# A decoder layer's attention loop with its body laid out anew: work moved between iterations on all five queues

**Trace summary.** One profiled execution on the slowest core, in us unless ns is written; L12 is line 12 of the kernel. 1 busy time (PEld: TensorE's weight loads), 2 busy tenths in 40 slices (PEclk: granted clock), 3 DMA queues, 4 the chain that ended last, 5 costly groups with the idle time before them and its releaser, 6 DMA issues. The chain is left out here.

```text
span 2689.4 us, 58457 instructions
## 1 busy us (share of the span) xinstructions
PE 2531.5 (94%) x19514; PEld 1794.1 (67%) x19514; DVE 2032.4 (76%) x3601; ACT 1252.4 (47%) x1934; POOL 808.3 (30%) x1339
## 2 busy tenths in 40 slices
PE   4999999999999999999999988999999999998999
PEld 3777777777777777777777764444444434447888
DVE  4776677767776777677767766888899999997665
ACT  2343434343434343434343434777688854443333
POOL 2443334333333333333333331222255520000000
PEclk9999999999999999999999997999999999999999
DMA  3011011101110111011101103777689889899997
GB/s 91 26 38 38 29 34 38 38 29 34 38 38 29 34 38 38 29 34 38 38 29 34 38 22 135 266 266 266 222 289 290 287 283 322 303 306 350 331 335 256
DMA packets 169865, 361.39 MB, mean 134 GB/s; under 512 B 22315, under 2 KB 62827, under 8 KB 169835
## 3 DMA queue, kind: packets, MB, share of 16 engines
q1 hardware_dynamic: 144139, 290.75, 32.8%
q10 hardware_dynamic: 25696, 70.27, 6.6%
HBM read 184.79 MB, written 176.16 MB: 134 GB/s over the span
## 5 line engine op out<-in xcount | busy, mean ns | idle before, releaser
L1677 PE MATMUL ps<-R,wh 128*128 (+1 forms) x2304 | 697.6, 381 | 7.3 <-DVE R L1370 4.2
L1677 PE MATMUL ps<-R,wl 128*128 (+1 forms) x1152 | 438.4, 381 | 0.0
L1677 PEld LDWEIGHTS ps<-R,wh 128*128 128x128 f16 x2304 | 226.0, 98 | 300.7 <-issue 20.8
L1752 PE MATMUL ps<-wh,R 128*128 128x256 f16 x1536 | 253.0, 273 | 3.7 <-DVE R L1532 3.7
L1030 PEld LDWEIGHTS ps<-V,expT 128*128 128x128 f32 x2048 | 252.1, 193 | 0.4 <-ACT expT L738 0.4
L1030 PE MATMUL ps<-V,expT 128*128 128x34 f32 x2048 | 252.2, 268 | 0.1
L347 POOL TENSOR_TENSOR ve<-mv,epst 128x2 f32<-128x2 f32 x192 | 43.9, 229 | 652.3 <-DVE mv L476 652.3
L571 DVE TENSOR_REDUCE mtile<-ps 128x16 bf16<-128x1280 f32 x128 | 190.2, 1486 | 49.2 <-PE ps L854 49.2
L738 ACT ACTIVATE expT<-ps 128x512 f32<-128x512 f32 x320 | 176.9, 601 | 100.2 <-PE ps L864 73.9
L1752 PE MATMUL ps<-wl,R 128*128 128x256 f16 x768 | 210.0, 273 | 0.0
L1677 PEld LDWEIGHTS ps<-R,wl 128*128 128x128 f16 x1152 | 113.1, 98 | 129.5 <-issue 1.7
(11 more groups left out here) (232 smaller groups left out, 5712.5 us busy)
## 6 DMA issues: line engine op xcount, KB each, us to landing
gate_scratch<-gs ACTq DMA_DIRECT2D x96, 512.0 KB, 3.0
product_scratch<-gs SPq DMA_DIRECT2D x96, 512.0 KB, 4.1
R<-product_scratch SPq DMA_DIRECT2D x96, 512.0 KB, 6.5
gf<-gate_scratch SPq DMA_DIRECT2D x48, 512.0 KB, 4.6
gs<-gate_scratch SPq DMA_DIRECT2D x48, 512.0 KB, 4.7
level_scratch<-gz SPq DMA_DIRECT2D x96, 256.0 KB, 3.1
xf<-level_scratch SPq DMA_DIRECT2D x96, 256.0 KB, 3.4
xin<-in_x SPq DMA_DIRECT2D x64, 256.0 KB, 2.6
```

The lines of the kernel that those rows point to most:

```text
L1677: last = te.matmul(o, lhs[:, w, col:col + P], tokens(n, k, part), start=(k == 0 and q == 0), stop=(k == KC - 1 and q == 2))
L1752: last = te.matmul(o, lhs[par][:, c0:c0 + P], rhs[:, 2, w0:w0 + D], start=(k == 0 and q == 0), stop=(k == FT - 1 and q == 2))
```

**Timings so far.**

- time before, median of 3: 2694.32 us (2693.64 to 2694.54)
- the profiled execution's own time; its span: 2691.15 us; 2689.4 us
- granted TensorE clock, mean: 0.982
- busy, TensorE / weight load / VectorE / ScalarE / GpSimd: 94% / 67% / 76% / 47% / 30%
- attention phase, 75 to 1595 us: busy TensorE / VectorE / ScalarE / GpSimd: 1443 / 1068 / 607 / 576 us

**Computes.**

```python
x = x + linear_attention(layernorm(x)) @ Wout + bout      # relu(q), relu(k); out = q (k^T v) / (q sum k + eps)
x = x + softmax(q k^T / 4, masked) v @ Wo                 # q from layernorm(x); k, v from ctx (64 x 77 x 192)
x = x + quantised_ffn(layernorm(x))                       # 4-bit block weights, 16-bit activations with global maxima
```

**Change tried.** The queues of the attention loop are put into a new order, PSUM banks are given out anew, and one body more stands ahead of the loop (-2). TensorE does the key and value products and the sums of sequence b + 2, the query projection and the output projection of cross attention one body earlier than before. GpSimd's one function for the pair keys is cut into score keys (with a semaphore of their own) and exact keys, and its bias sum stands ahead of the steps of the norms. VectorE's steps become functions and are ordered anew; the masked sums now are made for b + 2 at the end of the body. The loads of x and ctx are for b + 3. In the diff below, the new bodies of VectorE, ScalarE and TensorE are shown by their new lines; the old bodies stand in the listing above.

```diff
         def bodies(eng, body):
 
 
-            body(-1, 1, -1)
-            body(0, 0, 0)
-            body(1, 1, 0)
-            with eng.Fori(1, NB // 2 - 1) as i:
+            for b in (-2, -1, 0, 1):
+                body(b, b % 2, b // 2)
+            with eng.Fori(1, NB // 2 - 2) as i:
                 body(i * 2, 0, i)
                 body(i * 2 + 1, 1, i)
-            body(NB - 2, 0, NB // 2 - 1)
-            body(NB - 1, 1, NB // 2 - 1)
-            body(NB, 0, NB // 2)
+            for b in range(NB - 4, NB + 1):
+                body(b, b % 2, b // 2)
 
...
+        def upto(n):
+
+            return min(n, NB) if isinstance(n, int) else n
+
+        CHUNKS = (1, 2, 0, 3, 4)
+
+        def exps_until(b, c):
+
+            return NCH5 * b + CHUNKS.index(c) + 1
...
             def body(b, par, h):
-                if there(b + 2) and not (isinstance(b, int) and b < 0):
-                    load_x(b + 2, par)
                 if there(b - 1):
                     sp.wait_ge(v_x2, b)
                     sp.dma_start(x2_d[b - 1], x2[1 - par][:].rearrange("p t d -> p (t d)")).then_inc(st_x2[1 - par], 16)
+                if there(b + 3) and not only(b, -2):
+                    load_ctx(b + 3, 1 - par)
+                    load_x(b + 3, 1 - par)
+                if there(b - 1):
                     store_xn(b - 1, 1 - par)
-                if there(b + 2) and not (isinstance(b, int) and b < 0):
-                    load_ctx(b + 2, par)
...
-            def keys(b, par):
+            half = A2[:, None, :, None]
+
+            def score_keys(b, par):
                 gp.wait_ge(v_kT, b + 1)
                 ge(gp, p_sT, 2 * (b - 1))
                 pool.tensor_tensor(kh[:], kTm[:], one[:, :, None].broadcast_to([P, 2, JP]), ALU.mult).then_inc(g_k, 1)
                 gp.wait_ge(g_k, 2 * b + 1)
+                pool.tensor_tensor(KS[par][:], kh[:, :, None, :].broadcast_to([P, 2, 2, JP]), half.broadcast_to([P, 2, 2, JP]),
+                                   ALU.mult).then_inc(g_ks, 1)
+
+            def exact_keys(b, par):
                 pool.tensor_tensor(kl[:], kTm[:], kh[:], ALU.subtract).then_inc(g_k, 1)
-                half = A2[:, None, :, None]
-                pool.tensor_tensor(KS[par][:], kh[:, :, None, :].broadcast_to([P, 2, 2, JP]), half.broadcast_to([P, 2, 2, JP]), ALU.mult)
-                gp.wait_ge(g_k, 2 * b + 2)
                 for part, k in enumerate((kh, kl)):
+                    if part:
+                        gp.wait_ge(g_k, 2 * b + 2)
                     pool.tensor_tensor(K1[par][part][:], k[:, :, None, 0:JA].broadcast_to([P, 2, 2, JA]),
                                        half.broadcast_to([P, 2, 2, JA]), ALU.mult)
                     last = pool.tensor_tensor(K2[par][part][:], k[:, :, None, JA:JP].broadcast_to([P, 2, HG, JB]),
...
-                if there(b - 1):
-                    ln_scale(2, b - 1)
-                    gp.wait_ge(v_xn[2], b)
-                if there(b + 1):
-                    add_bias(b + 1, 1 - par, nth(h, par, 1))
-                    ones_columns(b + 1, 1 - par)
-                    keys(b + 1, 1 - par)
-                if there(b + 2):
-                    ln_scale(0, b + 2)
+                if there(b + 2) and not only(b, -2):
                     if only(b, 0):
                         gp.wait_ge(a_mk, 3)
                     picks(b + 2, par)
                 if there(b + 1):
+                    add_bias(b + 1, 1 - par, nth(h, par, 1))
+                    score_keys(b + 1, 1 - par)
+                    ones_columns(b + 1, 1 - par)
+                if there(b - 1):
+                    ln_scale(2, b - 1)
+                if there(b + 1):
+                    exact_keys(b + 1, 1 - par)
                     ln_scale(1, b + 1)
+                if there(b + 3):
+                    ln_scale(0, b + 3)
...
                 s, t_ = there(b + 1), there(b)
                 if t_:
+                    maxima(b, 0)
+                if only(b, NB - 1):
+                    dve.wait_ge(p_smx, 1)
+                    vec.tensor_reduce(smt[:], ps[0:3, 2, 0:P], AX.X, ALU.max).then_inc(v_smx, 1)
+                if there(b + 2) and not only(b, -2):
+                    normalise(0, b + 2, xin[par], xn1)
+                if t_:
+                    maxima(b, 1)
+                if s:
+                    masked_keys(b + 1)
+                    linear_attention(b + 1)
+                if only(b, 0):
+                    spread_levels(2)
+                if only(b, 1):
+                    round_levels(2)
+                if only(b, NB - 4):
+                    spread_levels(1)
+                if only(b, NB - 3):
+                    round_levels(1)
+                if only(b, NB - 2):
+                    spread_levels(0)
                 if there(b - 1):
                     dve.wait_ge(v_x2, b)
                     stats(2, b - 1, x2[1 - par])
                     aggregate(2, b - 1)
                 if only(b, NB):
                     low_weights(1)
+                if s:
+                    dve.wait_ge(a_oT, b + 2)
+                    low(0, oT, VUP, v_oTl)
+                if only(b, NB - 1):
+                    round_levels(0)
+                    dve.wait_ge(p_smx, 2)
+                    vec.tensor_copy(smx[:], ps[:, 2, P:P + 3]).then_inc(v_smx, 1)
+                    dve.wait_ge(v_smx, 2)
+                    vec.tensor_scalar(wscale[:], smx[:], 1.0 / WTOP, None, ALU.mult)
+                    step(vec.reciprocal(rsm[:], smx[:]))
                 if there(b - 1):
                     normalise(2, b - 1, x2[1 - par], xn3)
+                if only(b, NB - 1):
+                    for w in range(3):
+                        scale_levels(w)
+                if s:
+                    first_residual(b + 1, 1 - par)
+                    small_values(b + 1, 1 - par)
+                    aggregate(1, b + 1)
+                if there(b + 2) and not only(b, -2):
+                    dve.wait_ge(a_xn[0], b + 3)
+                    low(3, xn1T, NUP, v_xl[0])
+                if s:
+                    normalise(1, b + 1, x1[1 - par], xn2)
                 if only(b, -1):
+                    block_scales(2)
                 if t_:
+                    cross_attention(b)
+                if only(b, NB - 1):
+                    low_weights(0)
+                if there(b + 3):
+                    dve.wait_ge(ld_x[1 - par], 16 * nth(h, par, 3))
+                    stats(0, b + 3, xin[1 - par])
                 if s:
+                    dve.wait_ge(a_xn[1], b + 2)
+                    low(6, xn2T, NUP, v_xl[1])
                 if there(b - 1):
                     dve.wait_ge(v_xn[2], b)
                     vec.tensor_reduce(at_batch(xmax, b - 1), xn3[:], AX.XY, ALU.max, apply_absolute_value=True)
                 if t_:
                     dve.wait_ge(a_o2T, b + 1)
+                    low(7, o2T, VUP, v_o2Tl)
+                if there(b + 3):
+                    aggregate(0, b + 3)
+                if only(b, -2):
+                    block_scales(0)
+                    block_scales(1)
+                if s:
+                    dve.wait_ge(a_q2, b + 2)
+                    vec.scalar_tensor_tensor(out=q2T[1][:].rearrange("p k n -> p (k n)"), in0=ps[:, 4, :],
+                                             scalar=QSCALE, in1=q2T[0][:].rearrange("p k n -> p (k n)"),
+                                             op0=ALU.mult, op1=ALU.subtract).then_inc(v_q2l, 1)
+                if t_:
+                    second_residual(b, par, nth(h, par, 0))
+                if there(b + 2):
+                    masked_sums(b + 2)
...
 
-                act.wait_ge(p_sT, 2 * b + (1 if c == 0 else 2))
+                act.wait_ge(p_sT, 2 * b + (2 if c == 0 else 1))
...
             def body(b, par, h):
                 s, t_ = there(b + 1), there(b)
                 if s:
+                    context(b + 1)
                     act.wait_ge(p_q, b + 2)
                     ge(act, p_num, b + 1)
+                    sc.activation(qT[:].rearrange("p k n -> p (k n)"), ps[:, 2, :], ACT.Relu, scale=1.0 / (WUP * NUP)).then_inc(a_q, 1)
                 if t_:
+                    act.wait_ge(p_m, b + 1)
+                    sc.activation(mrow[:], ps[:, 3, 0:N // 2].bitcast(BF16), ACT.Copy).then_inc(a_m, 1)
+                    ge(act, p_av, b)
+                    exponentials(b, CHUNKS[0])
                 if s:
+                    act.wait_ge(p_oT, b + 2)
+                    ge(act, p_att, b + 1)
+                    sc.activation(oT[0][:].rearrange("p k n -> p (k n)"), ps[:, 0, :], ACT.Copy, scale=VUP).then_inc(a_oT, 1)
+                if t_:
+                    for c in CHUNKS[1:]:
+                        exponentials(b, c)
+                if there(b + 2) and not only(b, -2):
+                    copy_xn(0, b + 2, 3, xn1T[0], NUP)
                 if only(b, NB):
                     high_weights(1)
                 if there(b - 1):
```

(197 more changed lines are left out.)

194 lines of the change are left out of this document (42 added, 152 removed).

**Predicted.** TensorE, busy 1,443 of 1,520 us, was taken to set the attention phase's pace, with gains of at most 76 us; gaps of 0.8 against 1.2 us a body gave 0.45 us times 62, 28 us: 2665 us, range 2635 to 2688.

**Effect.** New time over old: 0.9492, so faster.

The changed kernel takes 2557.53 us (median of 4, 2556.28 to 2558.45) against 2694.28 us (4 runs) of the kernel before on the same chip: ratio 0.9492, 95% interval 0.9476 to 0.9509. The profiled execution has a span of 2555.5 us, against 2689.4 us. The feed-forward phase's first product starts at 1512.4 us and no longer at 1649.8 us, so the whole gain of 137 us was made in the attention phase.

What follows compares the result with a forecast made beforehand.

Steps and rivals of the forecast that it cites:

- the idle time in the records bounds the gain, at most 76 us: Attention phase: nearly all of TensorE's 76.6 idle us stand at two VectorE waits; removing both gains at most 76 us.
- both recorded waits would go: TensorE's waits at the o2 transposes (0.74 us a body) and the numerator products (0.34) should both go.
- 2.2 us of key and value products: TensorE work forecast to stand between the weighted values and the o2 transposes, in a change meant to remove that wait.
- The 0.1 us forecast for the masked sums: A new TensorE gap of 0.1 us a body at the masked sums, counted within the 0.8 us.
- A new wait of 0.4 us at the end of VectorE's row of maximum, normalisation, maximum, masked keys: VectorE's row takes 4.15 us, TensorE has about 3.9 us of own products there; about 0.4 us a body with latencies.
- A new wait of 0.3 us for the low part of oT: At the projection: copy behind one exponential, low part (0.69 us) asked for after 0.44 us; about 0.3 us.
- GpSimd has its results ready well ahead: GpSimd, busy 38%, gets its keys ready well ahead; exact keys have most of a body; no product waits for it.
- The rival, that VectorE's strict order closes a longer loop (2713 us): VectorE's order, waiting more for ScalarE and GpSimd, closes a loop over 24.4 us; 0.3 us more a body; slower 0.09.
- The sum, 0.45 us a body and 28 us: Attention loop: 0.8 us of gap a body against 1.2, a gain of 0.45 us times 62 bodies, 28 us.
- the new costs: TensorE's gaps a body after the change: about 0.4 us, 0.3 us for oT and 0.1 us at masked sums, 0.8 us.
- the old waits: TensorE's gaps in a body of the kernel before: 1.2 us of 24.4 us, nearly all at two waits on VectorE.
- the added filling body: The one body more ahead of the attention loop: costs or gives a few us.

**Why the direction was right and the size wrong.**

The main cause: in each body TensorE lost about 2 us behind results of VectorE that it asked for too soon, and the new order puts other products in between. Counted from the start of one matmul group to the start of the next, the groups that shrank gave 2.37 us, of which 1.87 us stood at four waits for VectorE and 0.50 us in steps of about 0.1 us whose cause is open; those that grew took 0.53. The body went from 24.35 to 22.51 us and the kernel from 2694.3 to 2557.5 us. The largest single place is the transposes of o2, the output of cross attention, behind VectorE's softmax normalisation. With these transposes alone put back directly behind the weighted values, the changed kernel took 2656.4 us, so 96 of the 137 us went.

- **That the idle time in the records bounds the gain, at most 76 us: this step failed.** It took TensorE's 1443 busy us out of 1520 for work. A matmul's record can reach beyond the start that the next could have had, so each wait was under-told, by 0.06 to 0.21 us, and shorter ones were not seen: 1.25 us a body stood in the records, and 2.37 us came out. With the o2 transposes put early the record showed 1.18 us of idle where the body grew by 1.40. The Trainium skill warns of the same measure in *Perfetto Trace Analysis*, section "Identifying the Most-Contended Engine": matmul busy time is a poor measure of how near a kernel is to its limit, as matmuls are pipelined. This trace agrees: 108.2 ns busy a matmul before, 104.7 after.
- **That both recorded waits would go: right.** Neither the wait on o2 (45.9 us) nor that on the masked sums (20.9 us) is left. The forecast had 2.2 us of key and value products between the weighted values and the transposes of o2; it is half of these products, 1.30 us, and 0.44 us of xn2 transposes, 1.74 us in all. That was still enough: without them TensorE waited 1.34 us there. The 0.1 us forecast for the masked sums did not come; the scores in front of that wait take 0.26 us, and 0.25 where nothing is waited for.
- **A new wait of 0.4 us at the end of VectorE's row of maximum, normalisation, maximum, masked keys: did not come.** The row took 3.87 us (869.87 to 873.74, since its instructions overlap; their durations sum to 4.15), and TensorE's own work in that stretch took 4.30 us, not 3.9.
- **A new wait of 0.3 us for the low part of oT, the transposed output of linear attention: right**, 0.28 us (1.59 against 1.31 us).
- **GpSimd has its results ready well ahead: right as the change has it, but only so.** No wait of TensorE for it is in the record. With GpSimd's old order put back, bias sum and keys behind the third normalisation, the changed kernel took 2639.1 us, 79 us given back. In the old kernel the same freedom alone was a loss of 21 us.
- **The rival, that VectorE's strict order closes a longer loop (2713 us): did not come**, but such a loop exists. With both GpSimd's old order and the early o2 transposes put back, VectorE waits 2.50 us for GpSimd, with the product for o2 behind it, and the kernel takes 2858 us. That is 305 us more, where the two alone cost 79 and 96. Most of the excess is the clock: TensorE's stalls nearly add, 2.97 us a body against 1.27 and 1.34 alone, but behind the long one the granted clock is 0.50 to 0.52 for 3.3 us, which costs 1.68 us a body more.
- **The sum, 0.45 us a body and 28 us:** the new costs were forecast at 0.8 us and came to 0.53; the old waits were priced at 1.2 us, and the groups that shrank gave 2.37. For the added filling body a few us either way were forecast: the first two bodies became 9 us shorter in all, and some 11 us more were gained at the two ends of the loop. Nothing was forecast for the five old bodies that took 25.63 us in place of 24.36, at a mean granted clock of 0.93; the changed kernel has none. In the one looked at closely, the clock was 0.55 of full in the 3.8 us behind the wait for o2.

Taking single waits out of the old order brought less than its price: with TensorE using the o2 and the masked sums of the sequence before, the old kernel took 2643.4 us, 53 us less, as the waits for xn1T (the transposed first normalisation) and the second maximum came up behind them. With two more such places changed it took 2631.7 us. The rest, some 71 us by the ratios, no run here reached without the new order.

**What to carry to other kernels.**

For an engine whose instructions overlap, measure a wait from start to start against the same group in an unhindered stream, not by the idle time in the record; here the two differ by 0.06 to 0.21 us at each wait, and the records showed 1.25 us a body where the steps shrank by 2.37. Where many steps ask for a result one step after it is made, moving independent work between maker and user can gain more than taking out single waits: 137 us here against 53 for the two largest. A long stall can cost more than its length through the clock, so two changes undone together need not cost the sum of what they cost alone. An engine at 32% busy can still set the pace through the order of its queue, so where its longest job stands matters more than its load.

**What the hardware showed that was not expected.**

- **GpSimd beside VectorE.** VectorE's normalisation out of SBUF (128x256 float32) takes 413 ns on average in the kernel before and 407 in the changed one with GpSimd's old order. In the changed kernel both instructions of the third norm run beside GpSimd's exact keys and take 698 ns (body at 878.2 us), mean 542 over second and third norm. In the old kernel with GpSimd freed the mean is 643 ns, all of it from one instruction in four: the first of the second norm takes 1.35 us beside the bias sum. It starts 0.07 us behind the start of the bias sum and ends 0.15 us behind its end. Operations that read PSUM kept their 691 ns. The Trainium skill, *SBUF — State Buffer*, section "Who interferes with whom", states that only the port pair shared by VectorE and GpSimd contends, and that VectorE's tensor-scalar operation can take it. The runs fit this, though none of them separates the port from another cause. In the old order GpSimd's wait for the third normalisation kept the bias sum away from there, and taking it out cost 21 us, about half of it by the clock; in the new order putting it in costs 79.
- **The clock.** In the kernel before, every twelfth body is 1.28 us longer, at a mean granted clock of 0.93 where an ordinary body has 1.00. In one of them the stretch from the end of the recorded 0.71 us wait for o2 is this (columns: the stretch, its length, busy us (instructions) of TensorE, weight load, VectorE, ScalarE and GpSimd, the granted clock, DMA share, GB/s):

```profile
253.40:257.20 3.80, 3.75 (x19) 3.00 (x20) 1.38 (x2) 0.61 (x2) 0.00 (x0) 0.55 0.00 0
```

  The neighbouring bodies have the same wait and keep 1.00; why it is every twelfth stays open. With GpSimd's old order and the early o2 transposes both put back, a stall of 2.97 us in each body was followed by a stretch at a granted clock of 0.50 to 0.56, the 1.2 GHz level: 3.3 us in the ordinary body; in about every fourth body the clock was lower, in one of them 0.55 in the wait already and then 4.2 us. The mean clock from 75 to 1500 us was 0.92. With the o2 transposes alone put early, a stall of 1.34 us in each body, it was 0.99. So the longer stall cost more than its own length.
